# A gated feed-forward layer on one core: the last group's final sums are cut into two halves of the columns, with two stores in place of one

### What does this kernel compute?

```python
def reference(x, itok, cond_weights, w1, mean_w1, w2, mean_w2, w3, mean_w3):
    # x [32, 32, 512] f32; cond_weights [16, 32, 32]; w1, w3 [1792, 512]; w2 [512, 1792]
    def binary(w, base):
        d = w - base
        return base + jnp.mean(jnp.abs(d)) * jnp.sign(d)
    y = jnp.einsum('bct,bcd->bdt', x, cond_weights[itok])
    gate = jnp.einsum('bsh,ih->bsi', y, binary(w1, mean_w1))
    up = jnp.einsum('bsh,ih->bsi', y, binary(w3, mean_w3))
    h = jax.nn.silu(gate) * up
    return x + jnp.einsum('bsi,hi->bsh', h, binary(w2, mean_w2))
```

### What was edited?

The two last tiles of group 7 (12 matmuls of 256 columns in place of 6 of 512) are summed for columns 0 to 255 first, in group 7's own bank, and then for columns 256 to 511, in columns 256 to 511 of group 0's bank, which VectorE has read long before. VectorE's add for group 7 still covers all 512 columns and starts after the first half. A ninth add of 256 columns then adds what lies in group 0's bank. SyncE stores columns 0 to 255 after the first of these adds and columns 256 to 511 after the second.

```diff
+        LAST_PARTS = [slice(0, HIDDEN // 2), slice(HIDDEN // 2, HIDDEN)]
...
-            for g in range(GROUPS):
+            for g in range(GROUPS - 1):
                 sp.wait_ge(result_ready, g + 1)
                 sp.dma_start(out_dram[:, g, :], result[:, g, :]).then_inc(out_done, 16)
-            sp.wait_ge(out_done, 16 * GROUPS)
+            for i, columns in enumerate(LAST_PARTS):
+                sp.wait_ge(result_ready, GROUPS + i)
+                sp.dma_start(out_dram[:, GROUPS - 1, columns], result[:, GROUPS - 1, columns]).then_inc(out_done, 16)
+            sp.wait_ge(out_done, 16 * (GROUPS + 1))
...
-            def add_tile(u, g, start, stop):
-                dst = psum[:, OUT_BANKS[g], :]
+            def add_tile(u, g, start, stop, columns=slice(0, HIDDEN), bank=None):
+                dst = psum[:, OUT_BANKS[g] if bank is None else bank, columns]
...
-                w_set, m = u // 2 % 2, slice(u % 2 * UNIT, (u % 2 + 1) * UNIT)
+                w_set, m = u // 2 % 2, slice(u % 2 * UNIT + columns.start, u % 2 * UNIT + columns.stop)
...
-                    last = add_tile(u, g, False, False)
+                    last = add_tile(u, g, False, u == TILES - 3 and g == GROUPS - 1)
...
-                for g in range(HG, GROUPS):
+                for g in range(HG, GROUPS - 1):
                     add_tile(a, g, False, False)
                     add_tile(b, g, False, True).then_inc(group_done, 1)
+                first, second = LAST_PARTS
+                add_tile(a, GROUPS - 1, False, False, first)
+                add_tile(b, GROUPS - 1, False, True, first).then_inc(group_done, 1)
+                pe.wait_ge(result_ready, 1)
+                add_tile(a, GROUPS - 1, True, False, second, OUT_BANKS[0])
+                add_tile(b, GROUPS - 1, False, True, second, OUT_BANKS[0]).then_inc(group_done, 1)
...
                 dve.wait_ge(group_done, g + 1)
                 nc.vector.tensor_tensor(result[:, g, :], psum[:, OUT_BANKS[g], :], result[:, g, :],
                                         ALU.add).then_inc(result_ready, 1)
+            columns = LAST_PARTS[1]
+            dve.wait_ge(group_done, GROUPS + 1)
+            dve.wait_ge(result_ready, GROUPS)
+            nc.vector.tensor_tensor(result[:, GROUPS - 1, columns], psum[:, OUT_BANKS[0], columns],
+                                    result[:, GROUPS - 1, columns], ALU.add).then_inc(result_ready, 1)
```

More of the change, by code:

```diff
@@ L536, in step @@
                 p3(q)
-            def add_tile(u, g, start, stop):
-                dst = psum[:, OUT_BANKS[g], :]
+            def add_tile(u, g, start, stop, columns=slice(0, HIDDEN), bank=None):
+                dst = psum[:, OUT_BANKS[g] if bank is None else bank, columns]
                 half, i = g // HG, g % HG
                 n = slice(i * P, (i + 1) * P)
-                w_set, m = u // 2 % 2, slice(u % 2 * UNIT, (u % 2 + 1) * UNIT)
+                w_set, m = u // 2 % 2, slice(u % 2 * UNIT + columns.start, u % 2 * UNIT + columns.stop)
                 h_high, h_low = h_part(y_high, u)[:, half, n], h_part(y_low, u)[:, half, n]
-                nc.tensor.matmul(dst, h_high, w_high[:, w_set, m], start=start, stop=False)
-                nc.tensor.matmul(dst, h_high, w_low[:, w_set, m], start=False, stop=False)
-                return nc.tensor.matmul(dst, h_low, w_high[:, w_set, m], start=False, stop=stop)
+                part = columns.stop - columns.start < HIDDEN
+                nc.tensor.matmul(dst, h_high, w_high[:, w_set, m], start=start, stop=False, skip_group_check=part)
+                nc.tensor.matmul(dst, h_high, w_low[:, w_set, m], start=False, stop=False, skip_group_check=part)
+                return nc.tensor.matmul(dst, h_low, w_high[:, w_set, m], start=False, stop=stop,
+                                        skip_group_check=part)
             def bank_free(g):
```

### What did one profiled run look like?

One profiled execution on the slowest core, in us unless ns is written; L12 is line 12 of the kernel. 1 busy time (PEld: TensorE's weight loads), 2 busy tenths in 40 slices (PEclk: granted clock), 3 DMA queues, 4 the chain that ended last, 5 costly groups with the idle time before them and its releaser, 6 DMA issues.

```text
span 242.2 us, 2926 instructions
## 1 busy us (share of the span) xinstructions
PE 237.7 (98%) x1096; PEld 198.6 (82%) x1096; DVE 177.3 (73%) x214; ACT 135.7 (56%) x188; POOL 1.2 (0%) x5
## 2 busy tenths in 40 slices
PE   8999999999999999999999999999999999999994
PEld 8988888888888788888888888888888888888883
DVE  3989969989889789799999995796863452523053
ACT  5199978698999969985565641541423131322000
POOL 1000000000000000000000000000000000000000
PEclk9999999999999999999999999999999999999999
DMA  6999900467279846636522202020220660000044
GB/s 188 407 410 407 352 16 5 173 190 263 84 279 348 330 165 200 206 121 246 168 97 87 88 0 89 8 78 0 87 89 0 195 239 3 0 0 0 0 176 173
DMA packets 12190, 36.11 MB, mean 149 GB/s; under 512 B 1296, under 2 KB 1808, under 8 KB 12176
## 3 DMA queue, kind: packets, MB, share of 16 engines
q1 hardware_dynamic: 12176, 35.92, 42.2%
HBM read 33.82 MB, written 2.10 MB: 148 GB/s over the span
## 4 chain that ended last, share of the span: by engine, by line
PE 92%; DVE 3%; ACT 3%; DMA 1%; issue 0%; SPq 0%; DVEq 0%
PE psum L450 15%; PE psum L454 14%; PE psum L452 14%; PE psum L545 10%; PE psum L546 10%; PE psum L544 10%; PE psum L383 3%; PE psum L385 3%; PE psum L384 3%; DVE scratch L1061 2%; PE psum L410 2%; PE psum L430 2%; PE psum L411 2%; PE psum L431 2%; PE psum L432 2%; ACT y_high L616 1%
## 5 line engine op out<-in xcount | busy, mean ns | idle before, releaser
L544 PE MATMUL psum<-w_high,y_high 128*128 128x512 f32 x112 | 43.6, 389 | 0.0
L545 PE MATMUL psum<-w_low,y_high 128*128 128x512 f32 x112 | 43.6, 389 | 0.0
L546 PE MATMUL psum<-w_high,y_low 128*128 128x512 f32 x112 | 43.6, 389 | 0.0
L1030 DVE TENSOR_TENSOR y_low<-hidden,y_high 128x1024 fp32r<-128x1024 f32 x14 | 17.0, 1223 | 25.5 <-ACT y_high L740 25.3
L450 PE MATMUL psum<-y_high,w_high 128*128 128x512 f32 x88 | 34.4, 391 | 0.0
L740 ACT CAST y_high<-hidden 128x1024 fp32r<-128x1024 f32 x14 | 14.7, 1055 | 35.0 <-PE psum L546 35.0
L452 PE MATMUL psum<-y_low,w_high 128*128 128x512 f32 x88 | 34.3, 390 | 0.0
L454 PE MATMUL psum<-y_high,w_low 128*128 128x512 f32 x88 | 34.2, 389 | 0.0
L450 PE MATMUL psum<-y_high,plain_w_high 128*128 128x512 f32 x66 | 25.8, 391 | 0.0
L454 PE MATMUL psum<-y_high,plain_w_low 128*128 128x512 f32 x66 | 25.7, 389 | 0.0
L452 PE MATMUL psum<-y_low,plain_w_high 128*128 128x512 f32 x66 | 25.7, 389 | 0.0
(11 more groups left out here) (99 smaller groups left out, 412.0 us busy)
## 6 DMA issues: line engine op xcount, KB each, us to landing
ring<-in_m SPq DMA_DIRECT2D x34, 512.0 KB, 4.6
ring<-in_w SPq DMA_DIRECT2D x9, 512.0 KB, 3.8
hidden<-in_w SPq DMA_DIRECT2D x6, 512.0 KB, 13.3
scratch<-in_w SPq DMA_DIRECT2D x5, 512.0 KB, 3.7
hidden<-in_x SPq DMA_DIRECT2D x2, 1024.0 KB, 7.0
scratch<-in_x SPq DMA_DIRECT2D x1, 2048.0 KB, 9.8
out<-scratch SPq DMA_DIRECT2D x8, 256.0 KB, 2.0
hidden<-in_cond_w SPq DMA_DIRECT2D x1, 256.0 KB, 2.8
```

The lines of the kernel that those rows point to most:

```text
L544: nc.tensor.matmul(dst, h_high, w_high[:, w_set, m], start=start, stop=False)
L545: nc.tensor.matmul(dst, h_high, w_low[:, w_set, m], start=False, stop=False)
L546: return nc.tensor.matmul(dst, h_low, w_high[:, w_set, m], start=False, stop=stop)
L1030: nc.vector.tensor_tensor(h_part(y_low, u), hidden_of(u).rearrange("p (h t) -> p h t", h=2), h_part(y_high, u).bitcast(F32), ALU.subtract)\
```

### How fast was the old version?

| what | value |
|---|---|
| the profiled execution's own time | 243.93 us |
| its span in the profile | 242.2 us |
| PE (matmul) busy | 237.7 us, 98% of the span |
| PEld (weight load) busy | 198.6 us, 82% |
| DVE (VectorE) busy | 177.3 us, 73% |
| ACT (ScalarE) busy | 135.7 us, 56% |
| chain that ended last | PE 92%, DVE 3%, ACT 3%, DMA 1% of the span |
| granted PE clock | 0.999 of full speed |

### Did it help?

Change in run time: -0.19%.

With the change the kernel takes 243.59 us (median of 22 runs, 243.39 to 243.95) where the kernel before takes 244.02 us (22 runs, 243.81 to 244.55). The ratio is 0.9981, 95% interval 0.9975 to 0.9987: 0.46 us less, 0.32 to 0.61. The interval reaches across 0.2% of 244.02 us, which is 0.49 us, so the times don't say on which side of 0.2% the gain lies. The profiled execution took 243.60 us, its span is 241.8 us (before 243.93 and 242.2).

A forecast was written before the change was run, and what follows sets the result against it. At the end TensorE sets the pace, with the last add and store in series after it. Adds ending 0.15 us earlier and 0.27 us off the store sum to -0.42 us, hence 243.56 us, between 243.3 and 244.05.

The forecast's parts named there:

- the case it held likeliest: Whole kernel: time within 0.2% of the kernel before, chance 0.49, against 0.41 for faster and 0.10 for slower.
- Half-width matmuls 0.12 us apart, not held up by weight loads: TensorE, last group: twelve 256-column matmuls from 237.47 start 0.12 us apart; weight loads should not bind above 0.112 us.
- The rival in which the loads pace the matmuls at 0.19 us: TensorE, last group: matmuls can't start closer than 0.19 us, last add ends 0.6 us late, kernel takes 244.3 us.
- the chance of 0.10 for slower by over 0.2%: Whole kernel: chance of 0.10 that the change makes it slower by over 0.2%.
- The last add ends 0.15 us earlier: VectorE, end of kernel: the ninth add, 0.425 us long, ends near 239.57, 0.15 us earlier than the last add before.
- a little: VectorE, before the ninth add: its short wait for the add before, besides its wait for the second half's last matmul.
- The last store gives back 0.27 us: Last store: 128 KB takes 0.36 us less data time at the same rate, counted as 0.27 for 1 KB rows.
- The first half's store is out of the way of the second: Last two stores: the first half's, issued half a microsecond earlier, should not be in the last store's way.

### Why was the prediction right?

The prediction was 243.56 us, 0.42 less than before; measured were 243.59 us and 0.46 less (interval 0.32 to 0.61), from a kernel before that was itself 244.02. The time lay in its range of 243.3 to 244.05, and the change stayed just within 0.2% (0.19%), the case it held likeliest, though the interval reaches past 0.2%. **The main cause of the gain is that less of the output is left to move after the last sum: the last store holds 128 KB in place of 256 KB, which brings 0.30 of the 0.41 us that the traces show; the other 0.12 us (both are rounded) come from VectorE's last add covering 256 columns in place of 512, as the rest is added while TensorE still works.** Cutting only the last store of the kernel before to half moved the end of the span from 2.43 to 2.14 us after the last add; the change with its two stores put back into one kept the 0.12 us and lost the rest (2.44 us after the last add).

The mechanism was right, the closeness was partly luck. The prediction added up 0.15 us for the add and 0.27 for the store; the traces have 0.12 and 0.30, and the two misses of 0.03 cancel.

Point by point:

- *Half-width matmuls 0.12 us apart, not held up by weight loads.* Right. They started 0.120 us apart, while the weight loads were recorded with 0.19 us each as before. Twelve cost 12 x 0.120 = 1.44 us in place of 6 x 0.227 = 1.36, so TensorE lost 0.08 us. The shorter record of the last matmul (0.28 and not 0.39 us) wins none of it back, since that matmul also starts closer to the end: its result came 1.39 us after the start of the add of the group before, and 1.32 in the kernel before. The rival in which the loads pace the matmuls at 0.19 us and the kernel takes 244.3 us did not happen. It took a recorded length for a pace. Besides, its 244.3 us would have been only 0.13% slower, so the chance of 0.10 for slower by over 0.2% had no mechanism behind it.
- *The last add ends 0.15 us earlier.* Nearly right: 0.12. The add itself is 0.27 us shorter and TensorE's result comes 0.07 us later, both as forecast (0.27 and 0.08). What was too small is "a little", 0.04 us by its sum, for the wait between the full add and the ninth. The ninth add started 0.10 us after the end of the full one, and that, not TensorE's last sum, set its start, 0.08 us later than TensorE alone would have: -0.27 + 0.07 + 0.08 = -0.12.
- *The last store gives back 0.27 us.* Right in mechanism, a little too small: 0.30, from its issue to its landing (2.01 us before, 1.71 in the changed kernel). The prediction worked out 0.36 from the transfer rate and took 0.09 off for rows of 1 KB in place of 2 KB, a size that stood on no row. The deduction had the right sign and was too large. Each of the 16 DMA engines, which move the data, was busy for 0.70 us with the whole store and for 0.385 us with a store of half its size. That is 0.31 us less, near the measured 0.30; half of 0.70 would be 0.35, so the short rows cost about 0.03 us and not 0.09. The Trainium skill, page "DMA: Bandwidth & Descriptors", section "Anatomy of one DMA — SWDGE (gpsimd) path", has a fixed part of about 2.0 us and a part of bytes / 436e9 for DMAs issued by GpSimd. By these figures of the Trainium skill, halving 256 KB saves an estimated 0.30 us, and the traces agree in the difference (landing 2.01 us for 256 KB, 1.71 for 128 KB). They don't in the level, as the Trainium skill's figures make an estimated 2.6 us for 256 KB; here, issued by SyncE, 2.01 were measured.
- *The first half's store is out of the way of the second.* Right, but with little to spare. With the first half's store left out of the changed kernel, the span ended 2.13 us after the last add, just as with both; there the stores are issued 0.53 us apart. With the stores only 0.38 us apart, in the kernel that cuts add and store but leaves the sums whole, the end came 2.29 us after the last add, and 2.13 again when the first store was left out.

The last point also says what the halved sums are for. Without them add and store can be cut all the same, but then the second add starts after everything else, and the two stores fall close together: 243.96 us against 243.98, no gain that can be measured (by the traces 0.07 us). Halving the sums moves the first store ahead by enough to keep both parts of the gain.

What stays open: whether the second half could have been summed in group 7's own bank. Then a first add of 256 columns would do, and the ninth could start as soon as TensorE is ready, some 0.08 us sooner by the traces. A kernel written so gave no result; VectorE would read that bank there while TensorE is still summing into it. The Trainium skill, page "PSUM — Partial Sum Buffer", section "PSUM bank collisions raise a hardware error", says that two engines may not touch one bank and quadrant (a group of 32 partitions) at once, at disjoint columns either; no run here shows it. How a store delays its follower is settled only in part. With the stores 0.38 us apart the second one lost 0.16 us (the terms are rounded): about 0.05 because SyncE was still issuing the first, and 0.12 from its issue to its landing, of which its longer issue (0.43 in place of 0.33 us) explains 0.10 at most. Each of these is one profile, and issues of 0.41 to 0.69 us also occur among the first stores in some of the traces.

### What carries over to other kernels?

At the end of a kernel, all that follows the last sum is in series, so cut there what scales with size: the last store and the last add. Do it by having the first part finished earlier, not by splitting at the very end, where two adds and two close stores ate most of the gain. Halves of 256 columns cost TensorE only 6% more time for that group here. A gain this small (0.2%) is better attributed from a mark in the tail of the trace than from the total time, which carries the wander of all that came before. But take it from times that are fine enough: with the span read to 0.1 us, the store's share here looked like 0.36 us and is 0.30.

### What did the runs show of the hardware that was not expected?

- Two adds on VectorE without a wait between them overlapped: two of 0.42 us filled 0.76, the second starting 0.34 after the first, 0.08 before its end. With a wait for the completion of the add before (one of 512 columns, in the changed kernel) the second started 0.10 us after its end. An estimate of what such a wait costs a 256-column add is thus 0.18 us. The Trainium skill, page "VectorE: DVE Perf Modes", section "The DRAIN you can't avoid", reports a chain of eight copies that took the same time with a semaphore after each as with one at the end. Here the two overlapping adds raised a semaphore each as well, and it was waiting for it that cost time; for this case the measurement decides.
- A store issued 0.38 us after another of 128 KB took 1.82 us to land in place of 1.71, and its issue took 0.43 us in place of 0.33, in one profile each; one issued 0.53 us after another lost nothing.
- Halving a 256 KB store by halving its rows, from 2 KB to 1 KB, saved 0.30 us of 2.01. A 1 KB row kept a DMA engine busy for 0.048 us, 55% of what a 2 KB row took (0.087), so short rows cost something, but little.
